# Top-32 attention in a twelve-sublayer decoder: half of the heads marked by ranks of turned signs, and the recurrence outputs masked in halves

## The chip, the cores and the metric

The program runs on one core of one Trainium2 chip. Its engines are PE (TensorE: matmuls and transposes, written to PSUM), DVE (VectorE), ACT (ScalarE), POOL (GpSimd) and SP (SyncE); each works through its own list of instructions in order, and semaphores join them. The metric is the device time of one execution in microseconds (us), lower is better.

## The reference

The reference is a decoder of four layers with three sublayers each, on an input of 8 sequences of 256 tokens with 128 features, all in float32. Two of the twelve sublayers are touched.

Layer 3's self-attention has 16 heads of size 8. For each head and query all 256 scores are formed, the 32 largest of them are kept (of equal scores the first), a softmax is taken over those 32, and the values are mixed with it:

```
scores = q @ k.T * 8**-0.5          # 256 keys for each query
top, idx = top_k(scores, 32)
probs = softmax over the 32 kept scores, 0 elsewhere
out = (probs @ v) @ Wo.T + bo ; x = x + out
```

Layer 1's attention is a delta-rule recurrence over 8 heads of size 16; when the states are known, its outputs are causal scores `q @ k.T`, masked, times the updates.

## The kernel before

Activations lie feature-major in SBUF, 128 partitions (features) by 2,048 columns (tokens). A sublayer is one or more blocks, and each engine's list is written out by hand with named semaphores.

**`topk_attention` (L3651 to L3969)** works in 64 groups. A group `n` is two heads of one sequence, as four units of 128 queries by 256 keys: units 0 and 1 are the two query tiles of the first head, units 2 and 3 of the second. Scores of a group fill two PSUM banks, two units in each; even and odd groups use different pairs. The steps of a group are:

- PE `score` (L3719): four matmuls from 32 rows, the two heads in different row groups of the array.
- DVE `choose` (L3885, L3888), four rounds: MAX8 finds the 8 largest of each unit, MATCH_REPLACE8 replaces them in the buffer `raw` by a very low number. A replacement is two instructions, MATCH_VALUE_LOAD and MATCH_REPLACE8. After four rounds `top8` holds the 32 largest, and `raw` only what is not kept.
- ACT `soften`: the bias from the maximum (L3821), the sum of the 32 kept exponentials (L3823), then for each unit Exp of all scores into `probs` (L3827) and Exp of `raw` into `rest` (L3829).
- POOL `pick`: `probs - rest` (L3936) leaves the kept ones, times the inverse sum (L3938). The inverse sum is DVE's (L3910).
- PE `turn` (L3765): eight transposes into two banks; ACT `take_turned` (L3838) copies them; PE `mix` (L3742) multiplies by the values; ACT `take_heads` (L3846) copies each second group's result.

The loop over `t` staggers the groups. In step `t` PE runs `score(t+1)`, `project` of the next queries and keys (L3706, L3707; even `t`), `mix(t-2)`, every eighth time `put_out` (L3751, the output projection of a sequence), in odd `t` up to 15 `project_context` for the next sublayer, and `turn(t-1)`. ACT runs `soften(t-1)`, `take_turned(t-2)`, `take_queries` (L3811, even `t`), `take_heads` (odd `t`), `take_output` (L3852) and `take_context`. DVE works on group `t` meanwhile. `score(n)` waits until `soften(n-2)` has read the banks. POOL adds a finished sequence to the residual (L3944).

**`delta_outputs` (L2622 to L2776)** has 16 units (sequence, parity). PE `score` (L2670, L2673) makes four bands of masked scores in four banks, from 32 rows each; DVE multiplies all four by the causal mask in one instruction of 1,536 columns (L2749) and signals; PE `score(n)` waits for the mask of unit n-1, because the banks are the same, and then runs `mix(n-1)` (L2688). DVE also scales the turned outputs (L2755) and sums squares (L2760).

Of the kernel before, what the change touches and what calls it, by code (L numbers as in the profile page):

```python
# [14 lines left out]
P = 128  # L15
# [2606 lines left out]
def delta_outputs(c, k, q_odd, q_even, U, padded, masks, probs, oT, inv_q, gates, vt, o_t, squares, sums):  # L2622
# [27 lines left out]
    with nc.Block() as block:  # L2650
        @block.tensor
        def _(pe):
# [11 lines left out]
            def score(n):  # L2664
                b, e = units[n]
                src = (q_even, q_odd)[e]
                if n >= 1:
                    pe.wait_ge(c.scores_masked.sem, c.scores_masked.at(n))
                for j in range(4):
                    nc.tensor.matmul(scores(j)[:, 0:3:2, :], k[band[j], b * S:b * S + P], src[band[j], b * S:(b + 1) * S],  # L2670
                                     start=True, stop=True, tile_position=(32 * j, 0))
                for j in range(4):
                    mm = nc.tensor.matmul(scores(j)[:, 1, :], k[band[j], b * S + P:(b + 1) * S],  # L2673
                                          src[band[j], b * S + P:(b + 1) * S], start=True, stop=True,
                                          tile_position=(32 * j, 0))
                mm.then_inc(c.scores_ready.sem, 1)

            def mix(n):
                b, e = units[n]
                pe.wait_ge(c.scores_masked.sem, c.scores_masked.at(n + 1))  # L2680
# [12 lines left out]
                mm.then_inc(c.mixed_ready.sem, 1)  # L2693
# [47 lines left out]
        def _(dve):  # L2741
            v = nc.vector
            for n in range(len(units) + 5):
                if n < len(units):
                    b, e = units[n]
                    dve.wait_ge(c.scores_ready.sem, c.scores_ready.at(n + 1))
# [25 lines left out]
    for s, n in ((c.updates_moved, 4), (c.updates_placed, 4), (c.scores_ready, len(units)), (c.scores_masked, len(units)),  # L2772
# [878 lines left out]
def topk_attention(c):  # L3651
# [6 lines left out]
    NG, GROUPS, TILES = H // 2, B * H // 2, B * H // 4  # L3658
    a = Arena(c)
# [6 lines left out]
    top8, few = a.take(2, U, K // 8, 8), a.take(2, U, K)  # L3666
    values = c.T[:, 0, :].rearrange("p (t f) -> p t f", f=P)
# [11 lines left out]
    def held(tile):  # L3679
        return bank(6)[:, tile % 2 * S:(tile % 2 + 1) * S]  # L3680
# [14 lines left out]
    with nc.Block() as block:  # L3695
        @block.tensor
        def _(pe):
# [12 lines left out]
            def score(n):  # L3710
                tile = n // 2
                if n % 2 == 0:
                    pe.wait_ge(c.qk_taken.sem, c.qk_taken.at(tile + 1))
                if n >= 2:
                    pe.wait_ge(c.probs_ready.sem, c.probs_ready.at(n - 1))
                for u in range(U):
# [4 lines left out]
                mm.then_inc(c.scores_ready.sem, 1)  # L3721
# [10 lines left out]
            def mix(n):  # L3732
                b, tile = n // NG, n // 2
                pe.wait_ge(c.turned_copied.sem, c.turned_copied.at(n + 1))
                if n == 0:
# [3 lines left out]
                for kt in range(2):  # L3739
                    for head in range(2):  # L3740
                        at, lo = (n % 2 * 2 + head) * 32, (n % NG * 2 + head) * D
                        mm = nc.tensor.matmul(held(tile)[at:at + D, :], values[:, 2 * b + kt, lo:lo + D],  # L3742
# [4 lines left out]
            def put_out(b):  # L3747
                pe.wait_ge(c.out_copied.sem, c.out_copied.at(4 * b + 4))
                pe.wait_ge(c.qk_taken.sem, c.qk_taken.at(min(4 * b + 7, TILES)))
                for j in range(4):  # L3750
                    mm = nc.tensor.matmul(bank(7)[:, 0:S], wo[:, j, :], attended[:, b % 2, j, :], start=(j == 0),  # L3751
                                          stop=(j == 3))
                mm.then_inc(c.out_product.sem, 1)

            def turn(n):
# [5 lines left out]
                for head in range(2):  # L3761
                    for kt in range(2):
                        for q in range(2):
                            at = (kt * 2 + q) * P
                            mm = nc.tensor.transpose(bank(4 + head)[:, at:at + P],  # L3765
                                                     probs[:, n % 2, 2 * head + q, kt * P:(kt + 1) * P], ident)
                mm.then_inc(c.probs_turned.sem, 1)
# [16 lines left out]
            score(0)  # L3784
            make_values(1)
            make_values(2)
            for t in range(GROUPS + 3):
                if t + 1 < GROUPS:
                    score(t + 1)
                if t % 2 == 0 and t // 2 + 1 < TILES:  # L3790
                    project(t // 2 + 1)
                if t == 0:
# [3 lines left out]
                if t >= 10 and (t - 10) % NG == 0:  # L3796
                    put_out((t - 10) // NG)
# [6 lines left out]
        def _(act):  # L3804
# [10 lines left out]
            def soften(n):  # L3815
# [5 lines left out]
                ch.link(nc.scalar.activation(nbias[:, s, :], top8[:, s, :, 0, 0], ACT.Identity, scale=-SCALE))  # L3821
# [4 lines left out]
                for u in range(U):  # L3826
                    nc.scalar.activation(probs[:, s, u, :], scores(n)[:, u, :], ACT.Exp, bias=nbias[:, s, u:u + 1],  # L3827
                                         scale=SCALE)
                    ins = nc.scalar.activation(rest[:, s, u, :], raw[:, s, u, :], ACT.Exp, bias=nbias[:, s, u:u + 1],  # L3829
                                               scale=SCALE)  # L3830
                ins.then_inc(c.probs_ready.sem, 1)

            def take_turned(n):
# [3 lines left out]
                for head in range(2):  # L3837
# [3 lines left out]
            def take_heads(tile):  # L3841
# [4 lines left out]
                nc.scalar.copy(attended[:, b % 2, tile % 4, :], held(tile)).then_inc(c.out_copied.sem, 1)  # L3846
# [14 lines left out]
            for t in range(GROUPS + 4):  # L3861
                if 0 <= t - 1 < GROUPS:
                    soften(t - 1)
                if 0 <= t - 2 < GROUPS:
                    take_turned(t - 2)
                if t % 2 == 0 and t // 2 + 1 < TILES:
# [3 lines left out]
                if t >= 10 and (t - 10) % NG == 0:  # L3870
# [6 lines left out]
        def _(dve):  # L3877
# [3 lines left out]
            def choose(n, r):  # L3881
                src = scores(n) if r == 0 else raw[:, n % 2]
                for u in range(U):
                    ch.all_but(U - 1)
                    ch.step(v.max(top8[:, n % 2, u, r, :], src[:, u, :]))  # L3885
                for u in range(U):
                    ch.all_but(U - 1)
                    ins = v.match_replace(raw[:, n % 2, u, :], top8[:, n % 2, u, r, :], src[:, u, :], REPLACED)  # L3888
                    if r == K // 8 - 1 and u == U - 1:
# [33 lines left out]
            last = GROUPS - 1  # L3923
            dve.wait_ge(c.kept_summed.sem, c.kept_summed.at(GROUPS))
            dve.wait_ge(c.probs_picked.sem, c.probs_picked.at(GROUPS - 2))
            v.reciprocal(rsum[:, last % 2, :], sums[:, last % 2, :]).then_inc(c.sums_inverted.sem, 1)

        @block.gpsimd
        def _(pool):
# [3 lines left out]
            def pick(n):  # L3933
                mine = probs[:, n % 2]
                pool.wait_ge(c.probs_ready.sem, c.probs_ready.at(n + 1))
                ch.link(g.tensor_tensor(mine, mine, rest[:, n % 2], ALU.subtract))  # L3936
# [19 lines left out]
            for t in range(GROUPS + 4):  # L3956
                if 0 <= t - 1 < GROUPS:
# [6 lines left out]
    for s, n in ((c.qk_ready, TILES), (c.qk_taken, TILES), (c.scores_ready, GROUPS), (c.v_ready, 4), (c.v_taken, 4),  # L3964
                 (c.turned_copied, GROUPS), (c.mixed_ready, GROUPS), (c.out_copied, TILES), (c.out_product, B),
                 (c.probs_turned, GROUPS), (c.scores_max, GROUPS), (c.kept_summed, GROUPS), (c.probs_ready, GROUPS),
                 (c.outputs_kept, B), (c.sums_inverted, GROUPS), (c.probs_picked, GROUPS), (c.out_added, B),
                 (c.proj_ready, PIECES), (c.product_taken, PIECES)):
# [667 lines left out]
```

## Time and profile before

| | us |
|---|---|
| median of 3 runs | 2515.19 |
| lowest, highest | 2509.85, 2515.55 |
| the profiled execution: its time | 2510.24 |
| its span, first to last instruction | 2508.4 |
| busy: DVE, PE, ACT, POOL | 1736.4, 1871.5, 1134.2, 711.7 |
| mean granted clock of TensorE | 0.812 |

Times of rows are those of the profiled execution. A matmul's busy time is its latency, and matmuls overlap, so PE busy is not PE at its peak. The clock is a share of 2.4 GHz: 0.50 is 1.2 GHz and 1.00 is 2.4 GHz.

### The profile page before, as it was taken

What the parts mean: (1) busy time and instruction counts of PE and PEld (TensorE: products, weight loads), DVE (VectorE), ACT (ScalarE), POOL (GpSimd) and SP (SyncE); (2) the same over time, 40 slices, a digit from 0 to 9 for tenths busy, and PEclk for the clock granted to TensorE, in tenths of its full rate; (3) what the DMA queues carried; (4) which work ended last, traced back from release to release, by engine and by line L of the source; (5) the groups of instructions that cost most, each with busy time, mean ns of one, the idle gap of its engine ahead of it and who ended that gap; (6) DMA issues with size and microseconds to landing.
All of it is one profiled execution on the core that took longest, in us unless ns stands there. A gap on an engine that the chain in (4) does not pass through costs nothing. (4 is left out here: it accounts for less than half of the span.)

```text
span 2508.4 us, 36866 instructions
## 1 busy us (share of the span) xinstructions
PE 1871.5 (75%) x11751; PEld 1113.4 (44%) x11763; DVE 1736.4 (69%) x5543; ACT 1134.2 (45%) x3143; POOL 711.7 (28%) x620
## 2 busy tenths in 40 slices
PE   6996889853877999979997875565555555555778
PEld 2654447442445666644464553343333333333443
DVE  4236342267765666657746777999999999995655
ACT  3653442251315777731233654555555555454411
POOL 1200045014432333310032411444433433332130
PEclk8997899965998999989998896666666566566979
DMA  5000001400000000000200000000000000000000
GB/s 212 2 1 1 27 27 29 151 14 1 2 2 1 2 2 1 0 1 0 94 2 1 1 1 1 1 1 1 1 1 1 1 1 1 1 1 1 1 1 17
DMA packets 10591, 37.76 MB, mean 15 GB/s; under 512 B 1344, under 2 KB 7488, under 8 KB 9136
## 3 DMA queue, kind: packets, MB, share of 16 engines
q1 hardware_dynamic: 8880, 33.04, 3.4%
q0 software_dynamic: 1536, 2.59, 0.4%
q8 instruction: 85, 1.39, 0.2%
q14 instruction: 90, 0.74, 0.1%
HBM read 30.15 MB, written 5.51 MB: 14 GB/s over the span
## 5 line engine op out<-in xcount | busy, mean ns | idle before, releaser
L3719 PE MATMUL psum<-work 32*128 32x256 f32 x512 | 130.5, 654 | 291.8 <-ACT work L3829 291.8
L3888 DVE MATCH_REPLACE8 work<-work 128x256 f32<-128x256 f32 x768 | 304.8, 405 | 0.0
L3936 POOL TENSOR_TENSOR work<-work 128x1024 f32<-128x1024 f32 x64 | 150.6, 2354 | 494.5 <-ACT work L3829 494.5
L3885 DVE MAX8 work<-work 128x8 f32<-128x256 f32 x768 | 266.1, 406 | 0.0
L3719 PEld LDWEIGHTS psum<-work 32*128 32x128 f32 x512 | 77.6, 311 | 318.2 <-ACT work L3829 161.8
L709 POOL TENSOR_TENSOR work<-work 128x256 f32<-128x256 f32 (+2 forms) x144 | 133.3, 944 | 225.9 <-DVE work L997 225.9
L925 ACT ACTIVATE work<-work 128x128 f32<-128x128 f32 (+1 forms) x320 | 144.9, 454 | 19.1 <-DVE work L972 17.3
L3829 ACT ACTIVATE work<-work 128x256 f32<-128x256 f32 x256 | 128.4, 502 | 0.0
L3742 PE MATMUL psum<-work,tiles 128*8 128x256 f32 x512 | 117.2, 610 | 13.6 <-ACT work L3838 13.6
L3938 POOL TENSOR_TENSOR work<-work 128x1024 f32<-128x1024 f32 x64 | 121.1, 1892 | 6.2 <-DVE work L3910 1.2
L3827 ACT ACTIVATE work<-psum,work 128x256 f32<-128x256 f32 x256 | 117.4, 459 | 0.0
L3765 PE MATMUL psum<-small_weights,work 128*128 128x128 f32 x512 | 100.8, 362 | 15.6 <-POOL work L3938 15.6
L3765 PEld LDWEIGHTS psum<-small_weights,work 128*128 128x128 f32 x512 | 83.5, 191 | 61.9 <-POOL work L3938 42.5
L352 DVE RECIPROCAL work<-work 128x128 f32<-128x128 f32 x36 | 34.3, 952 | 107.2 <-ACT work L424 106.9
L3888 DVE MATCH_REPLACE8 work<-work,psum 128x256 f32<-128x256 f32 x256 | 102.8, 411 | 0.0
L966 DVE CUSTOM_DVE_ANT_0 work<-psum,work 128x128 f32<-128x128 f32 (+1 forms) x320 | 99.6, 367 | 2.8
L3885 DVE MAX8 work<-psum 128x8 f32<-128x256 f32 x256 | 90.5, 413 | 7.7 <-PE psum L3719 5.8
L891 ACT ACTIVATE work<-psum,big_weights 128x256 f32<-128x256 f32 x128 | 57.9, 473 | 76.3 <-PE psum L773 75.7
L2209 DVE TENSOR_TENSOR work<-work,psum 128x320 f32<-128x320 f32 (+1 forms) x56 | 32.0, 573 | 74.7 <-PE psum L2047 66.0
L1285 ACT ACTIVATE work<-psum 128x1024 f32<-128x1024 f32 x64 | 62.0, 1021 | 42.2 <-PE psum L1192 42.2
L273 PE MATMUL psum<-residual,small_weights 128*128 128x512 f32 x96 | 56.4, 719 | 31.7 <-PEq L169 17.8
L3823 ACT ACTIVATE work<-work 128x32 f32<-128x32 f32 x256 | 79.0, 310 | 2.1
(616 smaller groups left out, 4629.3 us busy)
## 6 DMA issues: line engine op xcount, KB each, us to landing
big_weights<-L0f_dram SPq DMA_DIRECT2D x1, 6117.5 KB, 29.3
big_weights<-L_dram SPq DMA_DIRECT2D x1, 5772.0 KB, 17.5
big_weights<-L_dram SPq DMA_DIRECT2D x1, 4952.5 KB, 15.8
choice_rows<-tiles SPq DMA_DIRECT2D x2, 1024.0 KB, 10.5
tiles<-choice_rows SPq DMA_DIRECT2D x8, 256.0 KB, 5.0
big_weights<-L_dram SPq DMA_DIRECT2D x1, 2027.0 KB, 20.2
big_weights<-L_dram SPq DMA_DIRECT2D x1, 1630.5 KB, 13.8
big_weights<-L0f_dram SPq DMA_DIRECT2D x1, 1630.5 KB, 6.4
```

The costliest lines, as they stand in the source:

```text
L709: ins = nc.gpsimd.tensor_tensor(part, part, rsum[:, g % 4, q:U:U // n].unsqueeze(2) .broadcast_to([P, n, seen(q)]), ALU.mult)
L925: ins = nc.scalar.activation(probs[:, g % 2, u, 0:seen(u)], src, ACT.Exp, bias=nbias[:, g % 2, u:u + 1], scale=scale, accum_out=sums[:, g ...
L966: ins = nc.vector.tensor_tensor_reduce(raw[:, s, u, 0:seen(u)], scores(g)[:, u, 0:seen(u)], mask(mb, u % 2)[:, 0:seen(u)], 1.0, NEG, ALU.a ...
L3719: mm = nc.tensor.matmul(scores(n)[:, u, :], qb[head, tile % 2, u % 2 * P:(u % 2 + 1) * P], kb[head, tile % 2, :], start=True, stop=True, t ...
L3742: mm = nc.tensor.matmul(held(tile)[at:at + D, :], values[:, 2 * b + kt, lo:lo + D], turned[:, n % 2, head, kt, :], start=(kt == 0), stop=( ...
L3765: mm = nc.tensor.transpose(bank(4 + head)[:, at:at + P], probs[:, n % 2, 2 * head + q, kt * P:(kt + 1) * P], ident)
L3827: nc.scalar.activation(probs[:, s, u, :], scores(n)[:, u, :], ACT.Exp, bias=nbias[:, s, u:u + 1], scale=SCALE)
L3829: ins = nc.scalar.activation(rest[:, s, u, :], raw[:, s, u, :], ACT.Exp, bias=nbias[:, s, u:u + 1], scale=SCALE)
L3885: ch.step(v.max(top8[:, n % 2, u, r, :], src[:, u, :]))
L3888: ins = v.match_replace(raw[:, n % 2, u, :], top8[:, n % 2, u, r, :], src[:, u, :], REPLACED)
L3936: ch.link(g.tensor_tensor(mine, mine, rest[:, n % 2], ALU.subtract))
L3938: g.tensor_tensor(mine, mine, rsum[:, n % 2, :].unsqueeze(2).broadcast_to([P, U, S]), ALU.mult) \
```

## The change

In `topk_attention`, for all groups but the last (`FINAL`), only units 0 and 1 are replaced in the fourth round. Units 2 and 3 are marked in another way. ACT takes the sign of (32nd largest - score), with its sum over the keys as `balance`. PE turns the signs (four bf16 transposes, into the unused half of bank 6), ACT squares them, and PE forms, in the bank that held the scores of units 2 and 3, a number for each key: -512 times the sign (`far`), plus a row of places, plus half-weighted prefix sums of the squares (the squares are 0 only where a score equals the threshold). ACT keeps it as Relu(2x + balance) in `ranks`, and POOL clips it to 0..1 and multiplies it into `probs`. So `rest` of units 2 and 3 isn't needed. As the ranks use the scores' bank, `score(t+1)` is in two parts with `rank(t-1)` and `project` between them, and the second part waits for `ranks_kept`. The bank of `mix` results is no longer double-buffered (`held`). Tables are made by POOL ahead of its loop.

The last group is replaced in full, and DVE instead of POOL subtracts and scales it unit by unit, turned by halves, one half copied by ACT and one by DVE; ACT takes the turned probabilities of group 62 ahead of `soften(63)`. Three quarters of the last `put_out` go ahead, and DVE adds the last output directly to the residual. In `delta_outputs` score and mask are done for two bands at a time.

```diff
+    ranks, balance = a.take(M, S), a.take(2, M)
+    signs_t = bank(6)[:, S:2 * S].bitcast(BF16).rearrange("p (t u q) -> p t u q", t=2, u=M)
...
+            def turn_signs(n):
+                pe.wait_ge(signs_ready.sem, signs_ready.at(n + 1))
...
+                for kt in range(2):
+                    for u in range(M):
+                        mm = nc.tensor.transpose(signs_t[:, kt, u, :], signs_by_unit[:, u, kt * P:(kt + 1) * P], ident16)
+                mm.then_inc(signs_turned.sem, 1)
+
+            def rank(n):
+                pe.wait_ge(squares_kept.sem, squares_kept.at(n + 1))
+                order = scores(n)[:, U - M:U, :]
+                nc.tensor.matmul(order.rearrange("p u k -> p (u k)"), far, signs, start=True, stop=False)
+                for u in range(M):
+                    nc.tensor.matmul(order[:, u, :], one_row[0:1, :], place_row[0:1, :], start=False, stop=False)
+                    for kt in range(2):
+                        mm = nc.tensor.matmul(order[:, u, :], squares[:, kt, u, :], prefix[:, kt, :], start=False,
+                                              stop=(kt == 1 and u == M - 1))
+                mm.then_inc(ranks_ready.sem, 1)
...
             for t in range(GROUPS + 3):
+                if 0 <= t - 1 < FINAL:
+                    turn_signs(t - 1)
                 if t + 1 < GROUPS:
-                    score(t + 1)
+                    score(t + 1, 0, U - M)
+                if 0 <= t - 1 < FINAL:
+                    rank(t - 1)
                 if t % 2 == 0 and t // 2 + 1 < TILES:
                     project(t // 2 + 1)
+                if t + 1 < GROUPS:
+                    score(t + 1, U - M, U)
...
-                ch.link(nc.scalar.activation(nbias[:, s, :], top8[:, s, :, 0, 0], ACT.Identity, scale=-SCALE))
+                ins = nc.scalar.activation(nbias[:, s, :], top8[:, s, :, 0, 0], ACT.Identity, scale=-SCALE)
+                marked = [] if n == FINAL else range(U - M, U)
+                for u in marked:
+                    m = u - (U - M)
+                    signed = nc.scalar.activation(signs_by_unit[:, m, :], scores(n)[:, u, :], ACT.Sign, scale=-1.0,
+                                                  bias=top8[:, s, u, LAST, 7:8], accum_out=balance[:, s, m:m + 1])
...
+            def square(n):
+                act.wait_ge(signs_turned.sem, signs_turned.at(n + 1))
+                nc.scalar.activation(squares.rearrange("p t u q -> p (t u q)"), signs_t.rearrange("p t u q -> p (t u q)"),
+                                     ACT.Square).then_inc(squares_kept.sem, 1)
...
+                for u in range(M):
+                    ins = nc.scalar.activation(ranks[:, u, :], scores(n)[:, U - M + u, :], ACT.Relu, scale=2.0,
+                                               bias=balance[:, n % 2, u:u + 1])
+                ins.then_inc(ranks_kept.sem, 1)
...
+                if t == GROUPS:
+                    take_turned(t - 2)
                 if 0 <= t - 1 < GROUPS:
                     soften(t - 1)
+                if 0 <= t - 1 < FINAL:
+                    square(t - 1)
+                if 0 <= t - 2 < GROUPS and t != GROUPS:
                     take_turned(t - 2)
+                if 0 <= t - 1 < FINAL:
+                    keep_ranks(t - 1)
...
+                replaced = U - M if r == LAST and n < FINAL else U
...
-                for u in range(U):
+                for u in range(replaced):
...
-                ch.link(g.tensor_tensor(mine, mine, rest[:, n % 2], ALU.subtract))
+                ch.link(g.tensor_tensor(first, first, rest[:, n % 2, 0:U - M], ALU.subtract))
+                pool.wait_ge(ranks_kept.sem, ranks_kept.at(n + 1))
+                ch.link(g.tensor_scalar(ranks, ranks, 1.0, 0.0, ALU.min, ALU.max))
+                ch.link(g.tensor_tensor(marked, marked, ranks, ALU.mult))
...
```

and in `delta_outputs` (DVE's side; PE's score is cut in the same way):

```diff
-                    v.tensor_tensor(probs[n % 2], c.psum[:, 0:4, 0:3 * P].rearrange("p j (a x) -> p j a x", x=P),
-                                    masks[:, b % 4].unsqueeze(1).broadcast_to([P, 4, 3, P]), ALU.mult) \
-                        .then_inc(c.scores_masked.sem, 1)
+                    for half in range(2):
+                        two = slice(2 * half, 2 * half + 2)
+                        dve.wait_ge(c.scores_ready.sem, c.scores_ready.at(2 * n + half + 1))
+                        v.tensor_tensor(probs[n % 2][:, two], c.psum[:, two, 0:3 * P].rearrange("p j (a x) -> p j a x", x=P),
+                                        masks[:, b % 4].unsqueeze(1).broadcast_to([P, 2, 3, P]), ALU.mult) \
+                            .then_inc(c.scores_masked.sem, 1)
```

## Rows read from the trace of the kernel before

**Rows 1.** Busy time of the page, with share of the span and instructions

```profile
PE 1871.5 (75%) x11751; PEld 1113.4 (44%) x11763; DVE 1736.4 (69%) x5543; ACT 1134.2 (45%) x3143; POOL 711.7 (28%) x620
```

**Rows 2.** Windows: length, busy by engine, granted clock, DMA share; a stretch of the groups

```profile
1900.00:2000.00 100.00, 55.10 (x228) 31.13 (x224) 99.59 (x420) 52.94 (x180) 35.48 (x18) 0.62 0.00 1
```

**Rows 3.** One line's instructions: ns min/median/max, first and last start

```profile
L3821 ACT ACTIVATE work<-work x64: 198/208/210, 1538.3 to 2276.7; 128x4 f32<-128x4 f32 x64
```

**Rows 4.** Timeline of DVE, two replacements in a row: start, length

```profile
1806.05 0.40 DVE L3888 MATCH_REPLACE8 work<-work 128x256 f32<-128x256 f32 x1
1806.37 0.07 DVE L3888 MATCH_VALUE_LOAD work<-work 128x8 f32 x1
1806.44 0.40 DVE L3888 MATCH_REPLACE8 work<-work 128x256 f32<-128x256 f32 x1
```

**Rows 5.** Timeline of one group, from its last replacement on

```profile
1810.15 0.21 ACT L3821 ACTIVATE work<-work 128x4 f32<-128x4 f32 x1 [2.57 <-DVE work L3888]
...
1811.62 0.45 ACT L3827 ACTIVATE work<-psum,work 128x256 f32<-128x256 f32 x1
...
1814.24 0.51 ACT L3829 ACTIVATE work<-work 128x256 f32<-128x256 f32 x1
...
1814.80 2.08 PE L3719 MATMUL psum<-work 32*128 32x256 f32 x8 [5.27 <-ACT work L3829]
1814.82 2.36 POOL L3936 TENSOR_TENSOR work<-work 128x1024 f32<-128x1024 f32 x1 [7.30 <-ACT work L3829]
...
1817.26 1.89 POOL L3938 TENSOR_TENSOR work<-work 128x1024 f32<-128x1024 f32 x1
```

**Rows 6.** Timeline of PE: a score and a turn elsewhere

```profile
1528.45 1.14 PE L3719 MATMUL psum<-work 32*128 32x256 f32 x8
...
1820.16 1.10 PE L3765 MATMUL psum<-small_weights,work 128*128 128x128 f32 x8
```

**Rows 7.** Windows: the recurrence outputs, then four of the groups; columns as before

```profile
709.00:751.50 42.50, 30.30 (x560) 19.99 (x552) 30.16 (x27) 5.78 (x16) 13.55 (x20) 0.98 0.01 2
1802.56:1805.98 3.42, 2.72 (x12) 1.54 (x14) 3.42 (x16) 1.51 (x4) 2.71 (x2) 0.50 0.02 5
1805.98:1809.39 3.41, 2.99 (x14) 1.72 (x10) 3.41 (x17) 0.37 (x1) 1.54 (x1) 0.50 0.00 0
1809.39:1812.80 3.41, 0.14 (x1) 0.00 (x0) 3.21 (x13) 2.62 (x13) 0.00 (x0) 1.00 0.00 0
```

**Rows 8.** Groups by line: xcount | busy us, mean ns | idle before

```profile
L925 ACT ACTIVATE work<-work 128x256 f32<-128x256 f32 x192 | 94.9, 494 | 11.8 <-DVE work L972 10.0 <-PE psum L787 1.7
L1139 POOL TENSOR_SCALAR work<-tiles,big_weights 128x512 f32<-128x512 f32 x12 | 18.6, 1568 | 48.6 <-DVE tiles L1320 48.6
L2603 POOL TENSOR_TENSOR work<-work 128x512 f32<-128x512 f32 x12 | 15.3, 1272 | 0.0
L4333 PE MATMUL psum<-work,small_weights 128*128 128x512 bf16 x30 | 11.2, 380 | 1.2 <-PEq L1575 1.2
```

**Rows 9.** One line's instructions: the only table load of these groups

```profile
L3823 ACT ACT_TABLE_LOAD  x1: 1283/1283/1283, 1538.5 to 1538.5; - x1
```

**Rows 10.** Timeline of the recurrence outputs

```profile
731.25 1.76 DVE L2749 TENSOR_TENSOR work<-psum,work 128x1536 f32<-128x1536 f32 x1 [0.73 <-PE psum L2673]
...
732.92 0.41 DVE L2755 TENSOR_TENSOR work<-psum,work 128x256 f32<-128x256 f32 x1
...
733.06 0.71 PE L2670 MATMUL psum<-tiles 32*128 32x256 f32 x8 [0.72 <-DVE work L2749]
```

**Rows 11.** Timeline of the end, from the last group's softmax to the next sublayer

```profile
2276.66 0.21 ACT L3821 ACTIVATE work<-work 128x4 f32<-128x4 f32 x1 [3.72 <-DVE work L3888]
...
2291.20 3.40 PE L3751 MATMUL psum<-work,big_weights 128*128 128x256 f32 x8 [0.47 <-ACT work L3846]
...
2295.19 0.72 POOL L3944 TENSOR_TENSOR residual<-residual,work 128x256 f32<-128x256 f32 x1 [9.53 <-remote]
2296.22 1.28 ACT L410 ACT_TABLE_LOAD   x1 [1.11 <-PEq L3695]
```

More of the change, by code:

```diff
@@ L2666, in score @@
                 src = (q_even, q_odd)[e]
[L2667 to L2676, printed above, removed]
+                for half in range(2):
+                    if n >= 1:
+                        pe.wait_ge(c.scores_masked.sem, c.scores_masked.at(2 * n - 1 + half))
+                    for j in (2 * half, 2 * half + 1):
+                        nc.tensor.matmul(scores(j)[:, 0:3:2, :], k[band[j], b * S:b * S + P], src[band[j], b * S:(b + 1) * S],
+                                         start=True, stop=True, tile_position=(32 * j, 0))
+                    for j in (2 * half, 2 * half + 1):
+                        mm = nc.tensor.matmul(scores(j)[:, 1, :], k[band[j], b * S + P:(b + 1) * S],
+                                              src[band[j], b * S + P:(b + 1) * S], start=True, stop=True,
+                                              tile_position=(32 * j, 0))
+                    mm.then_inc(c.scores_ready.sem, 1)
             def mix(n):
                 b, e = units[n]
-                pe.wait_ge(c.scores_masked.sem, c.scores_masked.at(n + 1))
+                pe.wait_ge(c.scores_masked.sem, c.scores_masked.at(2 * n + 2))
                 if n == 0:
@@ L3658, in topk_attention @@
     NG, GROUPS, TILES = H // 2, B * H // 2, B * H // 4
+    FINAL = GROUPS - 1
     a = Arena(c)
@@ L3666, in topk_attention @@
     top8, few = a.take(2, U, K // 8, 8), a.take(2, U, K)
+    M, LAST = U // 2, K // 8 - 1
+    signs, squares = (a.take(M * S // 2).bitcast(BF16) for _ in range(2))
+    signs_by_unit = signs.rearrange("p (u k) -> p u k", u=M)
+    squares = squares.rearrange("p (t u q) -> p t u q", t=2, u=M)
+    ranks, balance = a.take(M, S), a.take(2, M)
+    ident16, far, place_row, one_row = (a.take(n // 2).bitcast(BF16) for n in (P, P, S, P))
+    prefix = a.take(2, S // 2).bitcast(BF16)
+    strict = a.take(P)
+    signs_ready, signs_turned, squares_kept, ranks_ready, ranks_kept = c.aux_s, c.aux_pe, c.aux_s2, c.aux_pe2, c.aux_s3
     values = c.T[:, 0, :].rearrange("p (t f) -> p t f", f=P)
@@ L3708, in project, with score @@
                     .then_inc(c.qk_ready.sem, 1)
-            def score(n):
+            def score(n, lo_unit, hi_unit):
                 tile = n // 2
-                if n % 2 == 0:
+                if n % 2 == 0 and lo_unit == 0:
                     pe.wait_ge(c.qk_taken.sem, c.qk_taken.at(tile + 1))
-                if n >= 2:
+                if n >= 2 and lo_unit == 0:
                     pe.wait_ge(c.probs_ready.sem, c.probs_ready.at(n - 1))
-                for u in range(U):
+                if n >= 2 and hi_unit == U:
+                    pe.wait_ge(ranks_kept.sem, ranks_kept.at(n - 1))
+                for u in range(lo_unit, hi_unit):
                     lo = (n % 2 * 2 + u // 2) * 32
@@ L3741, in mix @@
                         at, lo = (n % 2 * 2 + head) * 32, (n % NG * 2 + head) * D
-                        mm = nc.tensor.matmul(held(tile)[at:at + D, :], values[:, 2 * b + kt, lo:lo + D],
+                        mm = nc.tensor.matmul(held[at:at + D, :], values[:, 2 * b + kt, lo:lo + D],
                                               turned[:, n % 2, head, kt, :], start=(kt == 0), stop=(kt == 1),
@@ L3783, in _ @@
             make_values(0)
-            score(0)
+            score(0, 0, U)
             make_values(1)
@@ L3796, in _ @@
                 if t >= 10 and (t - 10) % NG == 0:
-                    put_out((t - 10) // NG)
+                    put_out((t - 10) // NG, 3 if t == GROUPS + 2 else 0, 4)
+                if t == GROUPS:
+                    put_out(B - 1, 0, 3)
                 if piece_at(t) is not None:
@@ L3836, in take_turned @@
                     act.wait_ge(c.mixed_ready.sem, c.mixed_ready.at(n - 1))
-                for head in range(2):
+                for head in range(1 if n == FINAL else 2):
                     ins = nc.scalar.copy(turned[:, n % 2, head].rearrange("p t s -> p (t s)"), bank(4 + head))
@@ L3885, in choose @@
                     ch.step(v.max(top8[:, n % 2, u, r, :], src[:, u, :]))
-                for u in range(U):
+                for u in range(replaced):
                     ch.all_but(U - 1)
                     ins = v.match_replace(raw[:, n % 2, u, :], top8[:, n % 2, u, r, :], src[:, u, :], REPLACED)
-                    if r == K // 8 - 1 and u == U - 1:
+                    if r == LAST and u == replaced - 1:
                         ins.then_inc(c.scores_max.sem, 1)
```

94 lines of the change are left out of this document (73 added, 21 removed).

## Prediction, as put on record before the result was seen

> **What bounds the kernel now.** I read the page first. DVE is busy 69% of the span and PE 75% [rows 1], but the shares are averages over stages, so I went to the windows of the touched stage. In the groups of the top-32 attention DVE is busy 99.6%, PE 55%, ACT 53%, POOL 35%, with a mean granted clock of 0.62 [rows 2]. So DVE sets the pace there and nothing else does. The first instruction of each group's softmax starts at 1538.3 for group 0 and at 2276.7 for group 63 [rows 3]: 738.4 / 63 = 11.72 us a group. The plain distance is 11.63; every eighth group has some tenths more where a semaphore is cleared.
>
> Then the timeline of one group, to see how much room the others have [rows 5]. Counted from the softmax's first instruction (zero = 1810.15; DVE has just ended the group), the exponentials end at 4.6, PE's score of the next group but one starts at 4.65 and takes 2.08, so it is ready at 6.75. DVE wants it at 11.7. The slack is 5 us, and that is what the change spends.
>
> **DVE's part.** A replacement costs 1806.44 - 1806.05 = 0.39 us of DVE, the load of the values included [rows 4]. Two fewer in each of 63 groups: 126 x 0.393 = 49.5 us. The period falls to 11.63 - 0.79 = 10.84, if the new chain behind the softmax fits into it. This is the main gain, and at most that.
>
> **The new chain, with TensorE's clock high and low.** It goes ACT signs - ACT softmax - PE first half of the score - PE rank - ACT relu - PE second half of the score - DVE. Its prices:
>
> - Signs: 256 columns with an accumulator take 0.49 on ACT [rows 8], a little less from PSUM: 0.47 each, +0.94. Two of the exponentials of `raw` fall away; a pair of exponentials goes by in 0.75 (1811.62 to 1814.24 holds three and a half pairs) [rows 5], so one is 0.38: -0.76. The softmax now ends at 4.65 + 0.2 = 4.85. A sign could cost 0.41 to 0.60; this moves the end by 0.25 at most.
> - Turning the signs (PE, 4 transposes, half the number of a turn that took 1.10 at the high clock [rows 6]) and squaring them (0.5 on ACT) is done while ACT is at its exponentials; squares at 5.4, ahead of the rank. Cover gone, it would be +1.
> - First half of the score. The two heads lie in different row groups and run side by side, so a half takes as long as the whole: 1.14 at the high clock [rows 6], 2.08 at the low one [rows 5]. The next full-height matmul can start at about 1.0 or 1.85.
> - Rank: one matmul of 512 columns and six of 256, 2,048 columns in bf16, as many as four of 512. A bf16 matmul of 512 takes 0.38 at the high clock [rows 8]. The score has four 32-bit passes behind each other in 1.14, so a further pass is (1.14 - 0.38) / 3 = 0.25. Four passes of the rank: 1.14 high, 2.08 low. From below 0.9 (if the small ones hide their loads), from above 1.6 (each a 0.25).
> - Relu, two of 256: 0.46 + 0.38 = 0.85. In even steps `project` (1.0 high, 2.0 low) runs on PE beside it.
> - Second half: 1.14 or 2.08 again.
>
> Sum at the high clock: 4.85 + 1.0 + 1.14 + 0.1 + 0.85 + 1.14 = 9.1, in even steps 9.2. DVE wants it at 10.9: slack 1.8, nothing is lost. Sum at the low clock: 4.85 + 1.85 + 2.08 + 0.1 + 0.85 + 2.08 = 11.8, in even steps 12.9: late by 0.9 and 2.0. So this kernel hangs on PE's clock, which before it did not.
>
> There is a second wait. ACT's next softmax is queued behind `take_heads` (odd steps), which waits for `mix`, which PE now starts only after the second half of the score. High clock: 9.1 + 0.9 + 0.4 = 10.4, in time for 10.84. Low: 11.8 + 1.9 + 0.4 = 14.1, so the next softmax starts 2.3 to 3.3 late and its whole chain with it. `put_out` (every eighth group) and `project_context` (eight odd steps at the start) lengthen the same wait by 1.3 to 3.4; the slack of 5 us hid them before.
>
> POOL: subtraction of half 1.27, clip, product 1.27 [rows 8], scaling 1.89 [rows 5]. A TENSOR_SCALAR of 512 took 1.57 [rows 8]; with constants in place of a vector it could be 0.6; I take 0.95. After the ranks: 0.95 + 1.27 + 1.89 + 0.2 = 4.3, so `turn` starts at 12.3 (before: 9.1), 1.5 into the next group. `take_turned` needs it at 5.3 there; hidden, also with 1.57. The ranks are single-buffered, and POOL's product is long done when they are next written.
>
> **What the clock does.** In the rows it falls after PE stood idle: the stretch at 1.00 with 0.14 us of PE work is followed by one at 0.50. It rises after PE ran nearly without a break: 2.99 of 3.41 us busy, then 1.00 [rows 7]. In the recurrence outputs, where PE has pauses of about 1 us, it stays at 0.98 [rows 7]. In the new loop PE at the low clock has 1.85 + 2.1 + 1.0 (project, half the time) + 2.1 + 1.9 + 2.0 + 0.6 = 11.5 us of work in a group: nearly no pause, so it rises in each group. At the high clock it has 6, with two pauses of 2 us (from `mix` to the late `turn`, and from the signs to the score). That lies between the two patterns. I estimate that about half of the groups begin their score low and rise on the way.
>
> The Trainium skill, in "TensorE: Matmul & The Clock Gate", part 4 on the PE-mode transpose, says that transposes don't count as activity for the clock. By that rule the new kernel, with four more transposes and its turns standing alone between two pauses, would stay low longer and belong to the slower rival below. The trace speaks against it: the stretch before the rise to 1.00 has the turn in over half of its 2.99 us [rows 7].
>
> **Sum for the likeliest case.** Of 63 groups about half begin low; a rise on the way halves what is left, so even steps are 0 to 0.9 late and odd ones, through `take_heads`, hand 1 to 2 us on to the next: 0.6 us per low group, 32 x 0.6 = 19. `put_out` (7) and `project_context` (8): 1.2 each, 18. Gain in the loop 49.5 - 37 = 12.5.
>
> The end. Before, 2296.22 - 2276.66 = 19.6 from the last softmax to the next sublayer [rows 11]. Now ACT first takes group 62's probabilities, which come late (softmax starts 2.5 to 4.5 later). Against that: POOL's 2.35 + 1.89 become a pipeline on DVE behind the exponentials, 2.4 shorter; the copy is halved, 0.4; `put_out` is one matmul pair instead of four (3.40 to 0.8) [rows 11], 2.6; DVE's 0.4 replaces ACT's 0.47 and POOL's 0.72, 0.9; the two turns overlap the work, 1.0. Together 7.3 - 3.3 = 4; between 1 and 7.
>
> The recurrence outputs. A unit is the mask's 1.76 and then the next score, 2.8 in all: about 15 of them fill the 42.5 us of the window [rows 7, 10]. A half mask takes 0.95 (1.76 for 1,536 columns, 0.41 for 256, so 0.14 fixed [rows 10]). DVE alone would need 1.9 + 0.4 = 2.3. But bands run side by side on PE, so two halves of a score take twice 0.87, with `mix` 0.8 and the turn about 2.6. So 0.2 x 16 = 3; between 8 and -1.
>
> The tables on POOL lie in the 20 us in which it has nothing yet.
>
> Sum: 2510.24 - 12.5 - 4 - 3 = 2490.7 for the profiled execution. The median of the runs lies 5 us above it, the lowest of the three at it; I take half: **2493 us**.
>
> **Rivals.**
>
> 1. *All hidden.* The clock stays high like in the recurrence outputs, DVE sets the pace throughout: 49.5 + 5 + 4 = 58 less, 2513 - 58 = 2455. For it: the pauses are shorter than before. Against it: they are twice those of the recurrence. 0.17.
> 2. *The rank chain sets the pace* (the other side). If groups mostly begin low, an odd group is 0.9 late and hands 2.4 on, its even successor is 2.0 + 2.4 late: 5.3 us a pair against 1.57 gained, up to +117 us. It decides from a mean delay of 0.9 us a group, where the 56.5 of gains are gone (with end and recurrence). With the clock low in three groups of four and some of the slack regained after each delay I get 1.2 us a group: 2513 - 56.5 + 76 = 2532. 0.23.
> 3. *Gain and waits cancel*: 0.75 to 1 us a group. 2505 to 2520. 0.13.
> 4. *A table load for the sign.* ACT changes function from Exp to Sign and back in each group; a load is 1.28 [rows 9], twice on the way to the score: the high-clock sum becomes 11.7, the odd loop 13.0; period about 12.6, +60 us: 2570. The Trainium skill, in "ScalarE: Activation LUTs", on table sets, names relu, copy, identity and abs as functions in every set, and not the sign, so by its list this could happen; no row here has a sign. In the rows Identity and Exp alternate with one load in all [rows 3, 9]. 0.02.
>
> The likeliest case has 0.45, with a range of its own of 2474 to 2507.
>
> **How the numbers follow.** 0.3% of 2515 is 7.5 us, about what a measurement can tell from no change. Faster: 0.17 + nearly all of 0.45, 0.61 or so, with a little of case 3: 0.63. Within 0.3%: 0.12. Slower: 0.23 and 0.02: 0.25. The range holds case 1's end and reaches to the middle of case 2: 2456 to 2530.
>
> **What would show it.** 1,024 - 126 = 898 replacements; groups 11 to 11.5 us apart instead of 11.72; DVE idle before its first MAX8 of a group, released by PE's score, in groups where the clock was 0.50 at the rank; ACT's first softmax instruction released by DVE in groups at the high clock, by `mix` behind `take_heads` at the low one; a granted clock above 0.62 in the stage. The prediction is wrong if the distance is 10.85 throughout, or above 11.7, or if the signs cost a table load.

## The result

The changed kernel takes 2597.02 us (median; 2589.22 to 2601.97) against 2515.37 before: ratio 1.0332, 95% interval 1.0318 to 1.0347, that is 3.3% slower. The forecast was 2493 with a range of 2456 to 2530, so both the direction and the time were wrong. What came is rival 2, the rank chain sets the pace, which had a chance of 0.23 and a price that was too low (2532; its upper bound, with the clock low in all groups, was not passed).

The page's busy times of the kernel after; the span is 2596.5 where it was 2508.4. DVE's busy time fell by 40 us [rows 1] while the span grew by 88.

```profile
PE 2113.8 (81%) x12412; PEld 1242.3 (48%) x12456; DVE 1696.4 (65%) x5317; ACT 1215.8 (47%) x3456; POOL 759.9 (29%) x753
```

The first instruction of each softmax (L3873 is now what L3821 was [rows 3]), with its first and last start: (2368.7 - 1540.1) / 63 = 13.15 us a group, where it was 11.72. 63 x 1.43 = 90 us, against 88 for the whole span, so the whole loss lies in this loop.

```profile
L3873 ACT ACTIVATE work<-work x64: 197/208/222, 1540.1 to 2368.7; 128x4 f32<-128x4 f32 x64
```

Windows of the kernel after (length, busy of PE, PEld, DVE, ACT, POOL, then the granted clock), the first the same stretch as in [rows 2]. DVE fell from 99.6% to 85% busy, PE rose from 55% to 79%, and the clock is 0.64 where it was 0.62. The other two show PE at 0.50 over 13.65 us in which it was never idle, and over 27.30 us in which it was busy for 21.77.

```profile
1900.00:2000.00 100.00, 78.72 (x300) 43.29 (x304) 84.78 (x350) 59.65 (x205) 40.86 (x33) 0.64 0.00 1
1887.23:1900.88 13.65, 13.65 (x37) 7.55 (x38) 9.78 (x42) 3.13 (x8) 5.04 (x4) 0.50 0.01 2
1904.30:1931.60 27.30, 21.77 (x71) 11.67 (x73) 18.87 (x78) 16.16 (x55) 10.98 (x10) 0.50 0.00 0
```

Who waited for whom in the groups (total us, times, longest). The view covers 1540 to 2340 us. DVE now waits for PE's score in 42 of its groups (44 of 63 up to the loop's end); before it did so once, at the start. ACT waits in its queue for the rank (L3757), for `mix` (L3782, ahead of `take_heads`) and for `put_out` (L3791).

```profile
ACT work L3908 <- PE psum L3757: 132.0, 61, 4.0
DVE work L3971 <- PE psum L3735: 115.3, 42, 5.2
ACT work L3925 <- PE psum L3782: 114.9, 29, 4.0
...
ACT work L3931 <- PE psum L3791: 37.4, 7, 6.7
```

The timeline of one group of the kernel after, at the low clock, to be laid beside [rows 5]:

```profile
1913.11 1.88 PE L3782 MATMUL psum<-work,tiles 128*8 128x256 f32 x8
...
1913.22 1.42 DVE L3971 MAX8 work<-psum 128x8 f32<-128x256 f32 x4 [4.56 <-PE psum L3735]
...
1915.04 0.37 ACT L3925 COPY work<-psum 128x256 f32<-128x256 f32 x1 [3.98 <-PE psum L3782]
...
1915.31 0.21 ACT L3873 ACTIVATE work<-work 128x4 f32<-128x4 f32 x1
...
1919.93 2.07 PE L3735 MATMUL psum<-work 32*128 32x256 f32 x4 [2.34 <-ACT work L3892]
...
1921.94 0.61 PE L3753 MATMUL psum<-work 128*128 128x512 bf16 x1
...
1924.30 0.84 ACT L3908 ACTIVATE work<-psum,work 128x256 f32<-128x256 f32 x2 [2.97 <-PE psum L3757]
...
1925.90 2.07 PE L3735 MATMUL psum<-work 32*128 32x256 f32 x4
...
1928.01 1.43 DVE L3971 MAX8 work<-psum 128x8 f32<-128x256 f32 x4 [3.87 <-PE psum L3735]
```

Zero is 1915.31. The first half of the score starts at 4.6, the rank at 6.6, relu at 9.0, the second half at 10.6, and DVE starts its group at 12.7. The prediction had 4.85, 6.7, 8.9 and 12.9 for an even step at the low clock. The first three rows show the second wait, that of ACT's queue. DVE stood idle for 4.56 us up to 1913.22, so it had ended its group at 1908.7. The softmax of that group started only at 1915.31, 6.6 late. ACT was first busy with the late ranks of the group before (until 1911.1); then the copy of the mixed heads stood ahead in its queue for 3.98 us, waiting for `mix`, and `mix` on PE stood behind the second half of the score.

The clock also changes within a group. These are the two half scores of the next group, the first at the high clock and the second at the low one:

```profile
1931.86 1.13 PE L3735 MATMUL psum<-work 32*128 32x256 f32 x4
...
1935.31 2.07 PE L3735 MATMUL psum<-work 32*128 32x256 f32 x4 [0.93 <-ACT work L3908]
```

Taken so for all 62 scores with ranks between their halves, and a half counted as low when the mean clock over it is under 0.75: 25 had both halves at the low clock, 27 the first half at the high clock and the second at the low one, 7 both at the high clock, and only 3 began low and rose on the way.

### The profile page after: what moved, and what is told of

Same layout as the page of the kernel before. It is cut to its first block and busy times, and to the rows that moved or that the text cites. A ratio compares the mean times of both kernels' runs of the same rounds, so it can differ in the third digit from the quotient of the medians.

```text
span 2596.5 us, 38569 instructions
## 1 busy us (share of the span) xinstructions
PE 2113.8 (81%) x12412; PEld 1242.3 (48%) x12456; DVE 1696.4 (65%) x5317; ACT 1215.8 (47%) x3456; POOL 759.9 (29%) x753
## 5 line engine op out<-in xcount | busy, mean ns | idle before, releaser
L3735 PE MATMUL psum<-work 32*128 32x256 f32 x512 | 218.8, 571 | 133.8 <-ACT work L3892 104.1
L3974 DVE MATCH_REPLACE8 work<-work 128x256 f32<-128x256 f32 x642 | 255.6, 408 | 0.0
L3735 PEld LDWEIGHTS psum<-work 32*128 32x128 f32 x512 | 123.8, 269 | 195.8 <-ACT work L3892 85.7
L4038 POOL TENSOR_TENSOR work<-work 128x512 f32<-128x512 f32 x63 | 80.0, 1269 | 265.1 <-ACT work L3892 264.8
L3806 PE MATMUL psum<-small_weights,work 128*128 128x128 f32 x512 | 114.0, 396 | 22.2 <-POOL work L4043 20.5
L3806 PEld LDWEIGHTS psum<-small_weights,work 128*128 128x128 f32 x512 | 93.6, 208 | 68.0 <-POOL work L4043 61.4
L4043 POOL TENSOR_TENSOR work<-work 128x1024 f32<-128x1024 f32 x63 | 119.3, 1893 | 4.9
L3908 ACT ACTIVATE work<-psum,work 128x256 f32<-128x256 f32 x126 | 52.9, 471 | 135.0 <-PE psum L3757 135.0
L3782 PE MATMUL psum<-work,tiles 128*8 128x256 f32 x512 | 111.2, 582 | 2.0 <-ACT work L3917 1.2
L4040 POOL TENSOR_SCALAR work<-work 128x512 f32<-128x512 f32 x63 | 38.7, 614 | 220.3 <-ACT work L3908 220.3
L966 DVE CUSTOM_DVE_ANT_0 work<-psum,work 128x128 f32<-128x128 f32 (+1 forms) x320 | 99.6, 367 | 2.8
L3887 ACT ACTIVATE work<-psum,work 128x256 f32<-128x256 f32 x256 | 99.7, 475 | 0.0
L2081 ACT ACTIVATE work<-psum 128x512 f32<-128x512 f32 (+1 forms) x64 | 33.0, 517 | 104.0 <-PE psum L2046 93.6
## 6 DMA issues: line engine op xcount, KB each, us to landing
choice_rows<-tiles SPq DMA_DIRECT2D x2, 1024.0 KB, 10.6
```

The lines of the kernel that those rows point to most:

```text
L966: ins = nc.vector.tensor_tensor_reduce(raw[:, s, u, 0:seen(u)], scores(g)[:, u, 0:seen(u)], mask(mb, u % 2)[:, 0:seen(u)], 1.0, NEG, ALU.a ...
L3735: mm = nc.tensor.matmul(scores(n)[:, u, :], qb[head, tile % 2, u % 2 * P:(u % 2 + 1) * P], kb[head, tile % 2, :], start=True, stop=True, t ...
L3782: mm = nc.tensor.matmul(held[at:at + D, :], values[:, 2 * b + kt, lo:lo + D], turned[:, n % 2, head, kt, :], start=(kt == 0), stop=(kt == ...
L3806: mm = nc.tensor.transpose(bank(4 + head)[:, at:at + P], probs[:, n % 2, 2 * head + q, kt * P:(kt + 1) * P], ident)
L4038: ch.link(g.tensor_tensor(first, first, rest[:, n % 2, 0:U - M], ALU.subtract))
L4043: g.tensor_tensor(mine, mine, rsum[:, n % 2, :].unsqueeze(2).broadcast_to([P, U, S]), ALU.mult) \
```

## The experiments

Theory A: the chain softmax - half score - rank - relu - half score takes 12.7 us at the low clock, where DVE would be ready after 10.9, and the clock does not rise. Theory B: the wait of ACT's softmax behind the copies that need `mix`, `put_out` or `project_context` hands each delay on to the next group and is the larger part. Rivals: the gain on DVE isn't there; the loss is PE's work and not its clock; it comes from the recurrence outputs. Each ratio is to the kernel before, run beside it. The medians of the kernel before lie between 2511.9 and 2515.4 in the four sets of runs, so a difference between medians of two sets (as each difference to the kernel after) is uncertain by some 3 us more.

**The recurrence outputs alone.** The kernel before with the `delta_outputs` of the kernel after.

> The kernel before with the recurrence outputs in halves and nothing else of the change. In the trace after the change a unit of them took about 2.46 us instead of 2.81; 16 units: 5.5 us less. All theories expect 2515 - 5.5 = 2510 (ratio 0.998), so that the whole loss, and 5 us more, lies in the top-32 attention. A rival to that: the halves cost something elsewhere (PE's clock after them), then 2515 or more.

2513.3 us, ratio 0.9999 (0.9986 to 1.0011), where 0.998 was expected. In its trace the half masks run from 707.0 to 747.8 (L2752, the last unit's first half at 746.9):

```profile
L2752 DVE TENSOR_TENSOR tiles<-psum,work x16: 947/953/958, 707.0 to 745.7; 128x768 f32<-128x768 f32 x16
L2752 DVE TENSOR_TENSOR work<-psum,work x16: 946/948/958, 709.7 to 747.8; 128x768 f32<-128x768 f32 x16
```

From the first mask of the first unit to that of the last are 40.8 - 0.95 = 39.9 us; before, the masks started from 705.0 to 748.1, 43.1, so this stretch is 3.3 shorter. The stage as a whole, from its first transpose to the next table load (701.7 to 754.9; before, 701.2 to 755.9), is only 1.4 shorter, because here its first mask came later: over 705 to 710 us the granted clock was 0.50, before it was 0.69. Either figure is as much as the run can tell from nothing. The loss isn't here.

**The gain alone.** The kernel before without the fourth replacement of units 2 and 3.

```diff
-                for u in range(U):
+                replaced = U - 2 if r == 3 and n < GROUPS - 1 else U
+                for u in range(replaced):
...
```

> The kernel before without the fourth replacement of units 2 and 3 of each group but the last, and with nothing in its place: it leaves out that part of the marking, so that eight scores too many of those units stay out of the kept ones. It measures the gain of the change by itself. Theory A (the gain is real, the chain that replaces it costs more): groups 10.84 us apart, 49.5 us less, 2466. Rival (DVE's time is not what sets the pace even before, or something else comes up at once): less than half of it, over 2490.

2463.06 us, ratio 0.9792 (0.9764 to 0.9821): 49 us less. The gain is real and it is DVE's. Groups are 10.94 us apart, though the clock in the same stretch is 0.62 as before.

**The copy of the heads later.** In the kernel after, on ACT:

```diff
                 if 0 <= t - 1 < FINAL:
                     square(t - 1)
+                if t % 2 == 0 and 0 <= t - 4 < GROUPS:
+                    take_heads((t - 4) // 2)
...
-                if t % 2 == 1 and 0 <= t - 3 < GROUPS:
-                    take_heads((t - 3) // 2)
```

> The kernel after, with ACT's copy of the mixed heads moved behind the next softmax and the square (one step later), so that a softmax is no longer queued behind mix. Theory A alone (the chain softmax - score - rank - relu - score at the low clock is too long by 1.9 us, that is all): no more than 10 us less, 2587 to 2597. Theory B (the queued wait hands each delay on and is the larger part): the softmax of odd groups starts at most 0.5 late instead of 2 to 4, about 31 x 1.8 = 55 us less, 2540.

2563.54 us, ratio 1.0204 (1.0175 to 1.0233): 33 us less than the kernel after, between what A (2587 to 2597) and B (2540) gave. The queued wait is real, but the larger part stays.

**Both heads in each half of the score.** In the kernel after, units 1 and 3 are marked in place of 2 and 3:

```diff
-                for u in range(lo_unit, hi_unit):
+                for u in [0, 1, 2, 3] if hi_unit - lo_unit == U else ([0, 2] if lo_unit == 0 else [1, 3]):
...
-                nc.tensor.matmul(order.rearrange("p u k -> p (u k)"), far, signs, start=True, stop=False)
                 for u in range(M):
-                    nc.tensor.matmul(order[:, u, :], one_row[0:1, :], place_row[0:1, :], start=False, stop=False)
+                    nc.tensor.matmul(order[:, u, :], far, signs_by_unit[:, u, :], start=True, stop=False)
+                    nc.tensor.matmul(order[:, u, :], one_row, place_row, start=False, stop=False)
...
```

DVE replaces units 0 and 2 in the last round, and ACT and POOL take units 1 and 3 for the marked ones; `place_row` is divided by 128, as 128 rows of ones now add it.

> The kernel after, with units 1 and 3 (second query tile of each head) marked by ranks instead of 2 and 3 (second head), so that each part of the score has both heads, which run side by side in two row groups; the place row is added by a matmul of 128 rows instead of one. Each part takes half: 0.65 at the high clock, 1.15 at the low one. Theory A: the chain from a softmax to the DVE start two groups on falls at the low clock from 12.7 to 10.9 and most waits of DVE go: 2500 to 2530. Theory B: mix starts as much earlier, so the same direction, but put_out and the odd steps still hold the softmax up: 2540 to 2560. If the score's two parts are not what is long: 2585 or more.

2488.96 us, ratio 0.9909 (0.9882 to 0.9935): 108 us less than the kernel after, more than either theory gave (2500 to 2530, 2540 to 2560), and 0.9% faster than before. Groups are (2259.1 - 1536.0) / 63 = 11.48 apart. The clock rose as well, to 0.71 in the same stretch:

```profile
1900.00:2000.00 100.00, 67.83 (x352) 39.98 (x348) 98.00 (x406) 67.61 (x232) 45.54 (x37) 0.71 0.00 1
```

So this run alone doesn't separate the length of the chain from the clock.

**Idle work for the clock.** In the kernel after, in `turn`, the wait for POOL comes behind six matmuls of constants:

```diff
             def turn(n):
-                pe.wait_ge(c.probs_picked.sem, c.probs_picked.at(n + 1))
...
                     pe.wait_ge(c.turned_copied.sem, c.turned_copied.at(n))
+                for _ in range(6 if 0 < n < FINAL else 0):
+                    nc.tensor.matmul(bank(4), ident16, prefix.rearrange("p t s -> p (t s)"), start=True, stop=True)
+                pe.wait_ge(c.probs_picked.sem, c.probs_picked.at(n + 1))
```

> The kernel after, with six bf16 matmuls of 512 columns each group, of constants, into bank 4 ahead of PE's wait for POOL in turn (that bank is free then and the turn overwrites them): idle work that fills the first of PE's two pauses. It changes nothing else. The clock theory: the granted clock in the stage rises from 0.63 to over 0.8, the chain from a softmax to DVE's start two groups on falls from 12.7 towards 10, and the time falls to 2500 to 2550, though PE has 1.3 to 2.6 us more work in each group. Rival (the clock is not the cause, PE's work is): the fill only adds work, 2600 to 2700.

2524.6 us, ratio 1.004 (1.0022 to 1.0057). Work that nobody needs makes the kernel 72 us faster. The clock in the stretch is 0.81, and of the 62 scores 36 have both halves at the high clock, where it was 7:

```profile
1900.00:2000.00 100.00, 82.19 (x370) 43.05 (x375) 91.94 (x382) 62.33 (x210) 42.06 (x34) 0.81 0.00 1
```

**The same with two matmuls.**

> e5 with two matmuls of fill instead of six. Clock theory: the fill works through the clock, so a clock in the stage between 0.63 and 0.80 goes with a time between 2597 and 2525; I expect about 0.67 and 2570. If the clock stays at 0.63, so must the time.

2580.12 us, ratio 1.0286 (1.0247 to 1.0325), where 2570 and a clock of 0.67 were expected. The clock over 1600 to 2200 us is 0.69, against 0.63 with none and 0.81 with six:

```profile
1600.00:2200.00 600.00, 471.91 (x1846) 253.03 (x1878) 505.61 (x2083) 346.90 (x1185) 247.00 (x199) 0.69 0.00 1
```

Time follows the clock in the three of them: 2597, 2580, 2525.

**Idle work in the kernel before**, as a control (four float32 matmuls of `c.HN[:, 0:CH]` at the same place).

> A control: the kernel before with idle work on PE ahead of its wait for POOL in turn (four float32 matmuls of 512 columns each group, of data at hand, into bank 4, which the turn overwrites). The clock theory says that the kernel before has 5 us of slack behind each softmax, so its time does not hang on the clock: the clock in the stage rises above 0.63 and the time stays within 0.3% of 2513. Rival (the fill helps in e5 for a reason that has nothing to do with the rank chain): faster than before by over 0.5%.

2513.53 us, ratio 1.0009 (0.9995 to 1.0022), with the clock at 0.83 in place of 0.62 and DVE 99.6% busy as before:

```profile
1900.00:2000.00 100.00, 76.75 (x291) 38.46 (x289) 99.59 (x420) 53.95 (x183) 34.70 (x17) 0.83 0.00 1
```

The kernel before has the same low clock and pays nothing for it; its 5 us of slack cover it.

**DVE's work put back** into the kernel after (`replaced = U`).

> The kernel after, with the fourth replacement of units 2 and 3 put back on DVE (its result is not used). If the rank chain and ACT's queue set the pace, as theories A and B say, DVE's 49.5 us are largely taken from its idle time: 2597 to 2620. If DVE still sets the pace in most groups: 2640 and more.

2607.72 us, ratio 1.0369 (1.0345 to 1.0394): 49.5 us more work on DVE cost 11 (9 by the ratios). Most of what the change saved had become idle time of DVE.

**Both remedies that leave the score alone**: the six matmuls, and all of ACT's copies behind `mix`, `put_out` and `project_context` moved behind the next softmax and square.

```diff
+                for _ in range(6 if 0 < n < FINAL else 0):
+                    nc.tensor.matmul(bank(4), ident16, prefix.rearrange("p t s -> p (t s)"), start=True, stop=True)
...
+                if t % 2 == 0 and 0 <= t - 4 < GROUPS:
+                    take_heads((t - 4) // 2)
+                if t >= 11 and (t - 11) % NG == 0 and t < GROUPS + 3:
+                    take_output((t - 11) // NG)
+                if t and piece_at(t - 1) is not None:
+                    take_context(piece_at(t - 1))
...
-                if t % 2 == 1 and 0 <= t - 3 < GROUPS:
-                    take_heads((t - 3) // 2)
-                if t >= 10 and (t - 10) % NG == 0 and t < GROUPS + 2:
-                    take_output((t - 10) // NG)
-                if piece_at(t) is not None:
-                    take_context(piece_at(t))
```

> The kernel after, with both remedies that leave the score as it is: the fill of e5 and ACT's copies moved as in e7. By themselves the fill took 72 us and the moved copies of the heads 34. If the clock and the queued wait are two steps of one chain, they overlap: groups about 11.2 to 11.5 apart, 2475 to 2500. If they only work on the same thing: 2515 to 2525, like e5.

2471.96 us, ratio 0.983 (0.9798 to 0.9861). Groups are (2247.2 - 1541.6) / 63 = 11.20 apart. That is 125 us less than the kernel after, more than the 72 of e5 and the 33 of e3 together, though e3 moved only `take_heads`. With a mostly high clock (0.84 in the stretch) and a free queue the change, with its score and ranks as they are, is 1.7% faster than before.

**The shorter score with the copies later.**

> The kernel of e4 (units 1 and 3 marked, both heads in each part of the score), with ACT's copies of the mixed heads, of the output product and of the context products all moved behind the next softmax and square. e4 had waits left in the groups of put_out and project_context and in odd groups. Theory B: these go too, groups 10.9 to 11.1 apart: 2460 to 2470. If what is left in e4 is the clock alone: no change from 2489.

2464.51 us, ratio 0.9809 (0.979 to 0.9828). Groups are (2227.9 - 1535.3) / 63 = 10.99 apart, and DVE is busy 99.8%, with the clock at 0.69:

```profile
1900.00:2000.00 100.00, 72.68 (x367) 42.93 (x365) 99.79 (x414) 69.84 (x240) 46.16 (x37) 0.69 0.00 1
```

DVE sets the pace again. A group of it at the low clock (zero at 1919.36, where the softmax starts): the half scores take 1.22 where they took 2.07, and the second one is ready at 10.5, 0.4 before DVE's 10.9.

```profile
1919.36 0.21 ACT L3873 ACTIVATE work<-work 128x4 f32<-128x4 f32 x1 [3.57 <-DVE work L3974]
...
1923.98 1.22 PE L3735 MATMUL psum<-work 32*128 32x256 f32 x4 [1.74 <-ACT work L3892]
...
1928.66 1.22 PE L3735 MATMUL psum<-work 32*128 32x256 f32 x4
```

**And with the fill.**

> e7 with the fill of e5. If the clock is worth anything once the chain is short enough: up to 5 us under e7, with a clock above 0.8. If the chain has slack at the low clock by then: as e7, or 5 to 10 slower from PE's extra work ahead of the turn.

2455.32 us, ratio 0.9771 (0.9751 to 0.9791), the fastest of all and 9 us less than e7, where up to 5 were expected. Its groups are (2229.3 - 1537.6) / 63 = 10.98 apart, as without the fill, and the profiled spans are 2454.3 and 2455.4; the two intervals touch. Whether the fill is worth anything here stays open.

## Why the prediction was wrong

- **What bounds the kernel before; DVE's gain.** Right: 49.5 us worked out, 49 measured by itself (e2).
- **The chain's prices.** Right: 12.9 forecast at the low clock in an even step, 12.7 in the row. The rank took 2.3 (2.08 forecast), the clip on POOL 0.61 (0.95), the softmax ended at 4.6 (4.85).
- **What the clock does: this is the step that failed.** It said that at the low clock PE has 11.5 us of work in a group, "nearly no pause, so it rises in each group", and that about half of the groups "begin their score low and rise on the way". 28 of 62 did begin low, so that part was near. But only 3 of them rose before the second half of the score; 25 stayed low, and 27 of the 34 that began high fell to the low clock on the way, so 52 of 62 second halves ran at the low clock. PE worked without a pause for 13.65 us at 0.50, and the clock of the stage is 0.64 after 0.62. I had read the rise in [rows 7] as the answer to PE's busy time. Raising the clock by idle work took back 72 of the 82 us that were lost (e5, with e10 between), and the clock has no price in the kernel before (e9). That isn't a share that belongs to the clock alone: a shorter score took back 108 us with the clock at 0.71, and moving one copy 33. Any of them shortens the same chain.
- **The second wait** was seen, and sized too low through the same step. All waits together (clock, queue, `put_out`, `project_context`) were forecast at 19 + 18 = 37 us; against e2's distance, which is what DVE needs, they came to (13.15 - 10.94) x 63 = 139. e3 puts 33 us on `take_heads` alone; e7 against e4 puts 24 on the copies together when the chain is short.
- **The 18 us for `put_out` and `project_context`** weren't measured alone. ACT waited 37.4 us for `put_out`, up to 6.7 at once, where I had allowed 1.2 for each. Not all of the wait is loss: before, ACT's wait for `put_out` was 22.5 us in all and cost nothing.
- **The rule of the Trainium skill on transposes** ("TensorE: Matmul & The Clock Gate", part 4), by which the change would belong to the slower rival, was set aside on one row, in which a rise followed a turn. The kernel did go the way that the rule pointed, but its trace doesn't bear the rule out. In this stretch at 0.50 the turn's transposes are 1.97 of PE's 2.93 us (the first line is all of PE, the second the turn alone; four bf16 transposes of signs took 0.63 more, partly beside it), and the clock then rose to 1.00:

```profile
2013.53:2016.94 3.41, 2.93 (x16) 2.07 (x12) 3.41 (x16) 2.83 (x15) 1.37 (x2) 0.50 0.00 0
2013.53:2016.94 3.41, 1.97 (x8) 1.57 (x8) 0.50 0.00 0
```

- **The end.** Right in size (this trace only, not measured alone): from DVE's last replacement (2366.0) to the next sublayer's table load (2381.4) 15.4 us; before, 2276.6 to 2296.2, 19.6; 4 less, as forecast. The last softmax started 2.7 late behind the copy of group 62 (3.3 forecast), and from it to the load are 12.7, 6.9 less than before (7.3 forecast).
- **The recurrence outputs.** Forecast 3; in e1's trace 3.3 between the first and the last mask and 1.4 for the stage; below what the runs can tell.
- **The table load for the sign** didn't come: in the trace after, ACT's loads stand at 1541.2 and 2381.4, ahead of the first exponentials and behind the last group, and Sign, Exp, Square, Relu and Identity run between them with none.

What stays open is what PE must run for the clock to rise: e4 raised it from 0.64 to 0.71 with less PE busy time (79 to 68 us in 100), e5 to 0.81 with more. The kernel after's trace gives one hint. The half scores, matmuls of 32 rows, fill 27% of the time at the low clock, yet 43 of the 53 rises had none of them in the 3 us ahead; and e4, which shortened them, raised the clock. No run changes them and nothing else, so this is not shown to be the cause.

## What to carry to other kernels

When work is moved from the engine that sets the pace to a chain over two others, compare the chain, from its trigger to the first wait of the bounding engine, with the new period at both clocks of TensorE, and believe the high one only where the loop's own rows show it. In this kernel PE's busy time was no promise of a high clock. When a score is cut in two, cut it so that each part still fills the row groups that ran side by side, and put copies that wait for the end of the chain behind the next thing that the chain needs from the same engine.

## What the runs showed of the hardware

- PE ran without a pause for 13.65 us with the granted clock at 0.50 (kernel after, 1887.23 to 1900.88).
- The clock rose from 0.50 to 1.00 after a stretch in which transposes were 1.97 and more of PE's 2.93 us (kernel after, up to 2016.94).
- Six matmuls of 512 bf16 columns in a group, whose results are overwritten, raised the mean clock of the stage from 0.63 to 0.81 and made the program 72 us (2.8%) faster; four float32 ones raised it to 0.83 in a kernel that gained nothing by it.
- Float32 matmuls of 32 rows at the low clock: two heads in two row groups, one tile each, took 1.22 us (e7); two tiles of one head 2.07 (kernel after); all four tiles 2.08 (kernel before).
